# Converting W2 during the attention part, with six conversions per weight load instead of four

## The chip, the cores and the metric

The kernel runs on all eight cores of one Trainium2 chip. Each core does the same work on other data, without talking to the others. The metric is the device time of the slowest core, in microseconds (us).

## The reference

For x of 4 batches x 2048 tokens x 2048 features the reference computes, cut to what matters:

```
xn = layernorm(x)
q, k, v = xn@Wq.T+bq (16 heads), xn@Wk.T+bk (8 heads), xn@Wv.T+bv (8 heads); rotary on q, k
qp, kp  = [sin(p), cos(p)]/sqrt(128), p = normalized(q or k) @ R.T        (per head)
s  = (per token: sum over heads of qp.kp times v) @ Wo.T + bo
h  = fwht(silu(xn@W1.T) * (xn@W3.T))          (8192 hidden features)
out = x + s * silu(h@W2.T)
```

The attention sum runs over heads inside one token, so that there is no product between tokens.

## The kernel before

Core c takes batch c // 2 and half of the heads (its queries, attention over all 2048 tokens), then 1024 tokens of its own for the rest. All matmuls are bf16; the weights lie in HBM as float32.

**Attention**, four chunks of 512 tokens. A chunk has a layer norm (`emit_ln_chunk`, its input comes over SP's queue), and then six projection jobs, numbered 0 to 5: two for Q, two for K, two for V. Job k multiplies the chunk with one weight tile of 128 x 8192, which lies in WA (even k) or WB (odd k), and load k brings that tile from HBM in one DMA of POOL's queue (`emit_p1g`, line 350; 2 MB in SBUF). The DMA changes float32 to bf16 on the way. Load k + 2 is issued when job k has let go of its buffer. Jobs 1 to 5 of the next chunk are interleaved with the head mixing of the present one: for each of four token tiles, DVE computes the 64 head products (`p3a`, line 751), POOL mixes four heads (`p3p`, lines 771 to 781) and DVE the other four (`p3m`), PE transposes the mix (`p4tr`, line 645), and then comes the next job (`p1t`, line 375; job 5 is `p1tv`, line 433). In POOL's program the order is: load 0, load 1, load 2, load 3, mix of tile 0, load 4, mix of tile 1, load 5, mix of tile 2, mix of tile 3. So POOL's mix of a tile stands behind the wait of the load ahead of it.

**Conversions.** W1, W3 and W2 are used twice, once for each 512 of the own tokens. `emit_casts` (line 338) therefore writes a bf16 copy of them to HBM (W1Bd, W3Bd, W2Bd), in 96 DMAs from HBM to HBM, each of 2 MB in and 1 MB out, all on POOL's queue, ahead of their use. Every load of chunks 1 to 3 is followed by up to four conversions, until 64 are issued (all of W1 and W3): 24, 24 and 16 in the three chunks. The 32 conversions of W2 come later, one for each step of the first pass over W1 and W3.

**Output projection** (`p4t`, line 839): four column blocks dc = 0 to 3. The tiles of Wo are loaded into WA and WB in turn (`emit_p4g`, line 316), the first two during the last chunk's mixing, the others when PE has let go of the buffer.

**Feed-forward**, two passes (oc2 = 0, 1) over 512 tokens each: layer norm, 32 steps over W1 and W3 (`p5g` loads them, lines 969 and 975; `p5t` multiplies, lines 994 and 999), a Hadamard transform with its first stage inline and the others through HBM (lines 1084 to 1140), 32 steps over W2 (`p7g`, `p7t`, line 1206). The load of a step waits for the buffer and for `tk.tok("dwe")`, the count of all conversions issued so far. In pass 0 that includes the conversion of the step before:

```
tk.wait(g, "pl", wcons[s1_], tk.tok("dwe"))
tk.inc(g.dma_start(...W1Bd...), s1_, 16)
...
emit_casts(g, kmax=1)
```

In the profile POOL's DMA queue is q0, SP's q1 and ACT's q10.

Of the kernel before, what the change touches and what calls it, by code (L numbers as in the profile page):

```python
# [10 lines left out]
BF16 = mybir.dt.bfloat16  # L11
# [49 lines left out]
def build_program(t_own=TOWN, t_batch=TBATCH, t_chunk=512, debug=False):  # L61
    nc = bass.Bass("TRN2", target_bir_lowering=False)
# [33 lines left out]
    dbg = {}  # L96
    if debug:
# [12 lines left out]
    tk = TK(nc, ctx, [  # L110
        "dxa", "dxb", "dwa", "dwb", "dwc", "dwd", "dcst", "dh", "dh2", "dh3",
        "dh4", "dh5", "dwe", "dbg",
        "do0", "do1", "do2", "do3", "xr0", "xr1", "xr2", "xr3", "pe", "dv", "ac", "po",
    ])
# [14 lines left out]
    WA = sb("WA", [128, 8192], BF16)  # L129
    WB = sb("WB", [128, 8192], BF16)  # L130
# [175 lines left out]
    pool_prev = [None]  # L306

    p4evt = {}

    def emit_p4g(blk, dc):  # L310
        buf, sem = (WA, "dwa") if dc % 2 == 0 else (WB, "dwb")

        def p4g(g, dc=dc, buf=buf, sem=sem):
            tk.wait(g, "pl", tk.tok("dbg"))
            tk.wait(g, "pl", wcons[sem])
            tk.inc(g.dma_start(
                bass.AP(buf, 0, [[8192, 128], [1, 8192]]),
                bass.AP(WOT, dc * 128 * 8192, [[8192, 128], [1, 8192]]),
            ), sem, 16)
            p4evt[("w", dc)] = tk.tok(sem)  # L320
        blk.gpsimd(p4g)
# [5 lines left out]
    cast_list = [(wd, ws, j)  # L327
                 for ws, wd in ((W1T, W1Bd), (W3T, W3Bd), (W2T, W2Bd))
                 for j in range(32)]
    cast_ptr = [0]  # L330

    def emit_casts(g, kmax=6, limit=96):
        for _ in range(kmax):
            if cast_ptr[0] >= min(len(cast_list), limit):
                return
            wd, ws, j = cast_list[cast_ptr[0]]
            cast_ptr[0] += 1
            tk.inc(g.dma_start(
                bass.AP(wd, j * 128 * 4096, [[4096, 128], [1, 4096]]),
                bass.AP(ws, j * 128 * 4096, [[4096, 128], [1, 4096]]),  # L340
            ), "dwe", 16)

    def emit_p1g(blk, c, ji):
        evt = evts[c]
        wd, bs, ob, oc = jobs[ji]
        buf, sem = (WA, "dwa") if ji % 2 == 0 else (WB, "dwb")

        def p1g(g, buf=buf, sem=sem, wd=wd, oc=oc, ji=ji, evt=evt):
            tk.wait(g, "pl", wcons[sem])
            tk.inc(g.dma_start(  # L350
                bass.AP(buf, 0, [[8192, 128], [1, 8192]]),
                bass.AP(wd, oc * 128 * 8192, [[8192, 128], [1, 8192]]),
            ), sem, 16)
            evt[("w", ji)] = tk.tok(sem)
            if c > 0:
                emit_casts(g, kmax=4, limit=64)
        blk.gpsimd(p1g)

    def emit_p1t(blk, c, ji):
# [93 lines left out]
    for ac in range(n_ac):  # L453
# [206 lines left out]
        with BLK() as blk:  # L660
            for ts in range(NT):
# [97 lines left out]
                if nxt is not None:  # L759
                    emit_p1t(blk, nxt, ts + 1)  # L760
                elif ts < 2:
                    emit_p4g(blk, ts)
# [54 lines left out]

    pctx.close()
    actx0.close()

    attn_done = [tk.tok("dv"), tk.tok("ac"), tk.tok("po")]
    with BLK() as blk:
        bank_tok = {}
        for dc in range(4):
            buf, sem = (WA, "dwa") if dc % 2 == 0 else (WB, "dwb")
            if dc >= 2:
                emit_p4g(blk, dc)

            for r in range(NSUB):
                def p4t(t, dc=dc, r=r, buf=buf):  # L830
                    tk.wait(t, "pe", p4evt[("w", dc)], bank_tok.get(r % 4), *attn_done)
                    bank = P[r % 4]
                    t.matmul(bank[:, :], ONES[:, :], BOs[:, dc * 512:(dc + 1) * 512],
                             start=True, stop=False)
                    last = None
                    for m in range(16):
                        lhsT = bass.AP(MIXT, r * t_batch + m,
                                       [[HQL * t_batch, 128], [16, 128]])
                        last = t.matmul(bank[:, :], lhsT,  # L839
                                        buf[:, m * 512:(m + 1) * 512],  # L840
                                        start=False, stop=(m == 15))
                    p4evt[("mm", dc, r)] = tk.inc(last, "pe")
                blk.tensor(p4t)

                if r % 2 == 0:
                    def p4v(v, dc=dc, r=r):
                        tk.wait(v, DVE, p4evt[("mm", dc, r)])
                        tk.wait(v, DVE, tk.tok("dv"))
                        bank_tok[r % 4] = tk.inc(v.tensor_copy(
                            bass.AP(SBf, r * DM + dc * 512, [[NSUB * DM, 128], [1, 512]]),  # L850
                            P[r % 4][:, :]), "dv")
                    blk.vector(p4v)
                else:
                    def p4a(a, dc=dc, r=r):
                        tk.wait(a, ACT, p4evt[("mm", dc, r)])
                        tk.wait(a, ACT, tk.tok("ac"))
                        bank_tok[r % 4] = tk.inc(a.copy(
                            bass.AP(SBf, r * DM + dc * 512, [[NSUB * DM, 128], [1, 512]]),
                            P[r % 4][:, :]), "ac")
                    blk.scalar(p4a)  # L860

            def p4w(t, dc=dc, sem=sem):
                pass
            wcons[sem] = tk.tok("pe")

    p4b_done = [tk.tok("pe"), tk.tok("dv"), tk.tok("ac")]
    mixt_ctx.close()

    if debug:
# [18 lines left out]
    for oc2 in range(n_oc):  # L888
# [69 lines left out]
        with BLK() as blk:  # L958
            upt = {}
            for gb in range(32):  # L960
# [3 lines left out]
                def p5g(g, gb=gb, b1=b1, s1_=s1_, b3=b3, s3_=s3_):  # L964
                    tk.wait(g, "pl", tk.tok("dbg"), *out_slot_tok, *xres_slot_tok)
                    tk.wait(g, "pl", xb_cons_dv[0], xb_cons_dv[1],
                            xb_cons_ac[0], xb_cons_ac[1])
                    tk.wait(g, "pl", wcons[s1_], tk.tok("dwe"))
                    tk.inc(g.dma_start(
                        bass.AP(b1, 0, [[8192, 128], [1, 4096]]),  # L970
                        bass.AP(W1Bd, gb * 128 * 4096, [[4096, 128], [1, 4096]]),
                    ), s1_, 16)
                    upt[("w1", gb)] = tk.tok(s1_)
                    tk.wait(g, "pl", wcons[s3_])
                    tk.inc(g.dma_start(
                        bass.AP(b3, 0, [[4096, 128], [1, 4096]]),
                        bass.AP(W3Bd, gb * 128 * 4096, [[4096, 128], [1, 4096]]),
                    ), s3_, 16)
                    upt[("w3", gb)] = tk.tok(s3_)
                    emit_casts(g, kmax=1)  # L980
                blk.gpsimd(p5g)

                for al in range(2):
# [180 lines left out]
        with BLK() as blk:  # L1164
# [3 lines left out]
            for dh_ in range(2):  # L1168
# [13 lines left out]
                for gb in range(16):  # L1182
                    buf, sem = (WA, "dwa") if gb % 2 == 0 else (WB, "dwb")
# [167 lines left out]
```

How the kernel before makes its waits and increments, by code:

```python
    def inc(self, instr, name, n=1):  # L43
        self.cnt[name] += n
        instr.then_inc(self.h[name], n)
        return (name, self.cnt[name])
# [4 lines left out]
    def wait(self, eng, ek, *toks):  # L51
        for t in toks:
            if t is None:
                continue
            name, v = t
            if v > 0 and self.waited.get((ek, name), 0) < v:
                eng.wait_ge(self.h[name], v)
                self.waited[(ek, name)] = v
```

## Time and profile before

| what | value |
|---|---|
| median of 2 runs | 3551.93 us (3456.53 and 3647.32) |
| the profiled execution | 3452.99 us |
| its span, slowest core (6) | 3451.3 us; the eight cores 3424.9 to 3451.3 |
| PE, DVE, ACT, POOL busy | 61%, 34%, 22%, 17% |
| attention | to 1341 us |
| output projection | 1341 to 1470 us |
| feed-forward, steps over W1 and W3, pass 0 / pass 1 | 1524 to 2083 / 2557 to 3031 us |

The span runs from the first to the last instruction of a core. The busy share of an engine is an average over parts with different limits. What an edit does is read from the part that it touches.

### The profile page before, as it was taken

What the parts mean: (1) busy time and instruction counts of PE and PEld (TensorE: products, weight loads), DVE (VectorE), ACT (ScalarE), POOL (GpSimd) and SP (SyncE); (2) the same over time, 40 slices, a digit from 0 to 9 for tenths busy, and PEclk for the clock granted to TensorE, in tenths of its full rate; (3) what the DMA queues carried; (4) which work ended last, traced back from release to release, by engine and by line L of the source; (5) the groups of instructions that cost most, each with busy time, mean ns of one, the idle gap of its engine ahead of it and who ended that gap; (6) DMA issues with size and microseconds to landing.
All of it is one profiled execution on the core that took longest, in us unless ns stands there. A gap on an engine that the chain in (4) does not pass through costs nothing.

```text
span 3451.3 us, 27810 instructions; the slowest of 8 cores (3424.9 to 3451.3 us)
## 1 busy us (share of the span) xinstructions
PE 2094.9 (61%) x9426; PEld 952.4 (28%) x9600; DVE 1156.8 (34%) x3388; ACT 758.8 (22%) x852; POOL 587.5 (17%) x635
## 2 busy tenths in 40 slices
PE   0934451643344104938988883198739999932987
PEld 0321121212111102513433330043314444400433
DVE  2144882686468794021111113201121111132011
ACT  4252125215311311242222220000042222200000
POOL 0212460355046342000000000000000000000000
PEclk9966665765667656969999995599959999955999
DMA  6588999999893110247777776835334444468453
GB/s 134 99 122 122 128 120 147 141 123 130 129 123 58 28 22 7 43 121 196 195 195 203 200 200 129 219 135 173 131 112 165 159 175 161 157 128 213 146 166 127
DMA packets 134091, 472.74 MB, mean 137 GB/s; under 512 B 11584, under 2 KB 93504, under 8 KB 97600
## 3 DMA queue, kind: packets, MB, share of 16 engines
q0 software_dynamic: 41152, 361.90, 49.8%
q1 hardware_dynamic: 50432, 75.50, 7.7%
q10 hardware_dynamic: 42368, 33.56, 4.0%
q8 instruction: 78, 1.28, 0.2%
q14 instruction: 61, 0.50, 0.1%
HBM read 589.55 MB, written 142.61 MB: 212 GB/s over the span
## 4 chain that ended last, share of the span: by engine, by line
PE 41%; DMA 26%; DVE 10%; POOL 9%; ACT 8%; issue 4%; ACTq 1%; DVEq 0%; POOLq 0%; SPq 0%
DMA W2Bd<-W2T 13%; PE p L1206 12%; PE p L375 7%; PE p L994 7%; PE p L999 7%; DMA U<-S 4%; DMA XBb<-XBAT 3%; PE p L839 3%; POOL PSCR L771 3%; DVE TMP L751 3%; DVE U L1093 3%; POOL PSCR L773 2%; PE p L433 2%; DMA S<-U 2%; POOL PSCR L776 1%
## 5 line engine op out<-in xcount | busy, mean ns | idle before, releaser
L1020 DVE TENSOR_TENSOR U<-GT,p 128x512 bf16<-128x512 bf16 x128 | 88.0, 688 | 843.5 <-ACT GT L1012 843.5
L1012 ACT ACT_TABLE_LOAD x128 | 164.2, 1283 | 771.6 <-PE p L999 761.0
L1206 PE MATMUL p<-WA,U 128*128 128x512 bf16 x1004 | 233.7, 389 | 144.2 <-DMA U<-S 124.8
L645 PE MATMUL pT<-IDENTs,SBf 128*128 128x128 bf16 x128 | 16.2, 307 | 448.2 <-POOL SBf L781 304.2
L994 PE MATMUL p<-XNT,WA 128*128 128x512 bf16 x1002 | 247.4, 400 | 58.0 <-DMA W3A<-W3Bd 43.3
L751 DVE SCALAR_TENSOR_TENSOR TMP<-QP,KP 128x128 bf16<-128x128 bf16 x1024 | 228.3, 286 | 117.9 <-POOL SBf L781 90.7
L994 PE MATMUL p<-XNT,WB 128*128 128x512 bf16 x1004 | 236.7, 386 | 22.6 <-DMA W3B<-W3Bd 11.9
L1206 PE MATMUL p<-WB,U 128*128 128x512 bf16 x1004 | 229.1, 384 | 8.3 <-DMA WB<-W2Bd 7.2
L999 PE MATMUL p<-XNT,W3A 128*128 128x512 bf16 x1004 | 230.4, 379 | 1.1
L999 PE MATMUL p<-XNT,W3B 128*128 128x512 bf16 x1002 | 229.6, 379 | 1.2
L1238 DVE TENSOR_TENSOR TMPR<-SBf,GT 128x512 bf16<-128x512 bf16 x32 | 13.6, 425 | 598.6 <-ACT GT L1221 595.3
L375 PE MATMUL p<-WA,XNT 128*128 128x512 bf16 x746 | 189.4, 408 | 3.8 <-issue 3.4
L1221 ACT ACT_TABLE_LOAD x4 | 5.1, 1283 | 794.1 <-PE p L1206 794.1
L1206 PEld LDWEIGHTS p<-WA,U 128*128 128x128 bf16 x1024 | 101.6, 100 | 272.4 <-issue 158.2
L771 POOL TENSOR_TENSOR PSCR<-VB,ROWS 128x1024 bf16<-128x1024 bf16 x64 | 129.6, 2025 | 173.0 <-DVE TMP L751 165.8
L994 PEld LDWEIGHTS p<-XNT,WA 128*128 128x128 bf16 x1024 | 103.4, 102 | 194.3 <-issue 88.6
L1084 PE MATMUL p<-U,BLK64b 128*128 128x512 bf16 x126 | 70.7, 575 | 123.5 <-DMA U<-S 95.8
L994 PEld LDWEIGHTS p<-XNT,WB 128*128 128x128 bf16 x1024 | 100.7, 99 | 150.5 <-issue 36.6
L645 PEld LDWEIGHTS pT<-IDENTs,SBf 128*128 128x128 bf16 x128 | 12.4, 138 | 454.7 <-issue 454.7
L1206 PEld LDWEIGHTS p<-WB,U 128*128 128x128 bf16 x1024 | 101.0, 99 | 131.8 <-issue 13.7
L999 PEld LDWEIGHTS p<-XNT,W3A 128*128 128x128 bf16 x1024 | 100.3, 98 | 120.8
L999 PEld LDWEIGHTS p<-XNT,W3B 128*128 128x128 bf16 x1024 | 100.2, 98 | 120.9
(160 smaller groups left out, 2805.0 us busy)
## 6 DMA issues: line engine op xcount, KB each, us to landing
W1Bd<-W1T POOLq DMA_DIRECT2D x32, 1024.0 KB, 78.7
W3Bd<-W3T POOLq DMA_DIRECT2D x32, 1024.0 KB, 71.7
WA<-W1Bd POOLq DMA_DIRECT2D x32, 1024.0 KB, 6.7
W3A<-W3Bd POOLq DMA_DIRECT2D x32, 1024.0 KB, 9.3
W2Bd<-W2T POOLq DMA_DIRECT2D x32, 1024.0 KB, 15.2
WB<-W1Bd POOLq DMA_DIRECT2D x32, 1024.0 KB, 6.7
W3B<-W3Bd POOLq DMA_DIRECT2D x32, 1024.0 KB, 8.7
WA<-W2Bd POOLq DMA_DIRECT2D x32, 1024.0 KB, 5.1
```

Of the source, the lines that this page charges most:

```text
L375: last = t.matmul(bank[:, :], XNT[:, k * t_chunk + ts * 128: k * t_chunk + (ts + 1) * 128], buf[:, k * 512:(k + 1) * 512], start=False, st ...
L433: last = t.matmul(bank[:, :], XNT[:, k * t_chunk + ts * 128: k * t_chunk + (ts + 1) * 128], WB[:, k * 512:(k + 1) * 512], start=False, sto ...
L751: ins = v.scalar_tensor_tensor(ATMP[:, j * 128:(j + 1) * 128], qsl, 1.0 / 64.0, ksl, op0=ALU.mult, op1=ALU.mult, accum_out=ROWS[:, 96 + h ...
L771: tk.inc(g.tensor_tensor(PSCR[:, :], vfull, abb, op=ALU.mult), "po")
L839: last = t.matmul(bank[:, :], lhsT, buf[:, m * 512:(m + 1) * 512], start=False, stop=(m == 15))
L994: last = t.matmul(pu[:, :t_chunk], b1[:, k * 256 + al * 128: k * 256 + (al + 1) * 128], XNT[:, k * t_chunk:(k + 1) * t_chunk], start=(k == ...
L999: last = t.matmul(pl_[:, :t_chunk], b3[:, k * 256 + al * 128: k * 256 + (al + 1) * 128], XNT[:, k * t_chunk:(k + 1) * t_chunk], start=(k = ...
L1012: upt[("silu", a_)] = tk.inc(a.activation(GT[:, (a_ % 2) * 512:(a_ % 2) * 512 + t_chunk], pu[:, :t_chunk], AF.Silu), "ac")
L1020: upt[("gate", a_)] = tk.inc(v.tensor_tensor(U[:, a_ * t_chunk:(a_ + 1) * t_chunk], GT[:, (a_ % 2) * 512:(a_ % 2) * 512 + t_chunk], pl_[:, ...
L1084: ins = t.matmul(bank[:, :], BLK64[:, :], U[:, ch * 512:(ch + 1) * 512], start=True, stop=True)
L1093: fw[("e64", ch)] = tk.inc(v.tensor_copy(U[:, ch * 512:(ch + 1) * 512], bank[:, :]), "dv")
L1206: last = t.matmul(bank[:, :], U[:, a_ * t_chunk + ts * 128: a_ * t_chunk + (ts + 1) * 128], buf[:, al * 1024 + dc * 512: al * 1024 + (dc + ...
```

## The change

- After each load of chunks 1 to 3 up to six conversions follow instead of four, and the limit of 64 is gone: all 96 are issued in the attention part, 36, 36 and 24 in the three chunks. In chunk 3 they follow loads 0 to 3, and none follows loads 4 and 5.
- The first pass over W1 and W3 issues no conversion any more, so that its wait on `dwe` has nothing new to wait for after the first step.
- In the output projection blocks 2 and 3 get two buffers of their own, WOA and WOB, in the space that the attention's buffers leave. Their loads wait for the end of the attention instead of for blocks 0 and 1.

```
-    def emit_p4g(blk, dc):
-        buf, sem = (WA, "dwa") if dc % 2 == 0 else (WB, "dwb")
+    p4wbuf = [None, None]
+    def emit_p4g(blk, dc, extra=()):
+        if dc < 2:
+            buf, sem = (WA, "dwa") if dc == 0 else (WB, "dwb")
+        else:
+            buf, sem = p4wbuf[dc - 2], ("dwc" if dc == 2 else "dwd")
...
-            tk.wait(g, "pl", tk.tok("dbg"))
+            tk.wait(g, "pl", tk.tok("dbg"), *extra)
...
-    def emit_casts(g, kmax=6, limit=96):
+    def emit_casts(g, kmax=6):
         for _ in range(kmax):
-            if cast_ptr[0] >= min(len(cast_list), limit):
+            if cast_ptr[0] >= len(cast_list):
...
             if c > 0:
-                emit_casts(g, kmax=4, limit=64)
+                emit_casts(g)
...
+    p4wbuf[0] = p4ctx.enter_context(nc.sbuf_tensor("WOA", [128, 8192], BF16))
+    p4wbuf[1] = p4ctx.enter_context(nc.sbuf_tensor("WOB", [128, 8192], BF16))
...
             if dc >= 2:
-                emit_p4g(blk, dc)
+                emit_p4g(blk, dc, extra=tuple(attn_done))
...
                     upt[("w3", gb)] = tk.tok(s3_)
-                    emit_casts(g, kmax=1)
```

The change moves instructions on POOL alone. The first place is POOL around loads 2 and 3 of chunk 1 and the mix that follows them; before:

```order
L350 DMA WA<-WKT 128x8192 [waits pe]
L338 DMA W1Bd<-W1T 32x16384 x4
L357 UNCONDITIONAL_BRANCH
L350 DMA WB<-WKT 128x8192 [waits pe]
L338 DMA W1Bd<-W1T 32x16384 x4
L357 UNCONDITIONAL_BRANCH
L771 TENSOR_TENSOR PSCR<-VB,ROWS 128x1024 [waits dv,ac,po]
```

And in the changed kernel, whose lines stand 4 further down here, the same place of POOL:

```order
L354 DMA WA<-WKT 128x8192 [waits pe]
L342 DMA W1Bd<-W1T 32x16384 x6
L361 UNCONDITIONAL_BRANCH
L354 DMA WB<-WKT 128x8192 [waits pe]
L342 DMA W1Bd<-W1T 32x16384 x6
L361 UNCONDITIONAL_BRANCH
L775 TENSOR_TENSOR PSCR<-VB,ROWS 128x1024 [waits dv,ac,po]
```

Two more conversions stand ahead of every load and of every mix. The second place is POOL from the last loads of Wo to the second step of pass 0; before:

```order
L316 DMA WA<-WOT 128x8192 [waits pe]
L321 UNCONDITIONAL_BRANCH
L316 DMA WB<-WOT 128x8192 [waits pe]
L981 UNCONDITIONAL_BRANCH
L969 DMA WA<-W1Bd 128x4096 [waits dv,ac,pe,dwe]
L975 DMA W3A<-W3Bd 128x4096
L338 DMA W2Bd<-W2T 32x16384
L981 UNCONDITIONAL_BRANCH
L969 DMA WB<-W1Bd 128x4096 [waits pe,dwe]
L975 DMA W3B<-W3Bd 128x4096
L338 DMA W2Bd<-W2T 32x16384
```

And the same place of POOL in the changed kernel:

```order
L320 DMA WOA<-WOT 128x8192 [waits dv,ac,po]
L325 UNCONDITIONAL_BRANCH
L320 DMA WOB<-WOT 128x8192
L991 UNCONDITIONAL_BRANCH
L980 DMA WA<-W1Bd 128x4096 [waits dv,ac,pe,dwe]
L986 DMA W3A<-W3Bd 128x4096 [waits pe]
L991 UNCONDITIONAL_BRANCH
L980 DMA WB<-W1Bd 128x4096
L986 DMA W3B<-W3Bd 128x4096 [waits pe]
```

The W2 conversions are gone from between the steps, and with them the wait on `dwe` (the conversions' semaphore) from the second step on; the loads of WOA and WOB wait for the attention's last instructions on DVE, ACT and POOL and no longer for PE.

## Rows read from the trace of the kernel before

**Rows 1.** Busy time by stretch: PE, PEld, DVE, ACT, POOL, PEclk, DMA share, GB/s
```profile
295.00:512.00 217.00, 109.13 (x477) 45.99 (x483) 166.11 (x659) 40.32 (x58) 118.64 (x106) 0.73 0.94 122
...
1524.00:2083.00 559.00, 482.44 (x2080) 210.84 (x2120) 88.30 (x128) 124.92 (x132) 51.99 (x98) 0.94 0.77 198
2557.00:3031.00 474.00, 457.42 (x2083) 208.21 (x2123) 88.30 (x128) 124.91 (x132) 34.69 (x66) 0.98 0.43 162
```

**Rows 2.** DMA queues, 185 to 1070 us: packets, MB, share of the 16 engines
```profile
q0 software_dynamic: 5664, 104.86, 92.4%
```

**Rows 3.** PE in order of time, jobs and transposes: start, duration, [idle before <-releaser]
```profile
351.33 0.58 PE L371 MATMUL p<-BKs,ONESs 1*128 1x512 bf16 x1 [1.74 <-ACT QB L396]
...
396.59 0.58 PE L371 MATMUL p<-BKs,ONESs 1*128 1x512 bf16 x1 [1.74 <-ACT KB L396]
...
483.44 0.58 PE L430 MATMUL p<-BVs,ONESs 1*128 1x512 bf16 x1 [4.80 <-ACT VB L420]
...
1067.86 0.58 PE L371 MATMUL p<-BVs,ONESs 1*128 1x512 bf16 x1 [1.74 <-ACT KB L396]
...
1103.77 1.01 PE L645 MATMUL pT<-IDENTs,SBf 128*128 128x128 bf16 x8 [17.86 <-POOL SBf L781]
1109.21 0.58 PE L430 MATMUL p<-BVs,ONESs 1*128 1x512 bf16 x1 [4.43 <-ACT VB L420]
```

**Rows 4.** POOL in order of time: loads 2 to 5 of chunk 1, load 4 of chunk 3
```profile
311.67 0.56 POOL L350 DMA_DIRECT2D WA<-WKT  x1 [121.49 <-PE p L375]
...
327.18 0.56 POOL L350 DMA_DIRECT2D WB<-WKT  x1 [12.98 <-PE p L375]
...
369.81 0.60 POOL L350 DMA_DIRECT2D WA<-WVT  x1 [21.36 <-PE p L375]
...
414.62 0.60 POOL L350 DMA_DIRECT2D WB<-WVT  x1 [20.93 <-PE p L375]
...
997.71 0.60 POOL L350 DMA_DIRECT2D WA<-WVT  x1 [21.51 <-PE p L375]
```

**Rows 5.** DMA issues: us to landing; those at 327, 370, 415, 998, 108
```profile
WB<-WKT POOLq DMA_DIRECT2D x1, 2048.0 KB, 53.3
...
WA<-WVT POOLq DMA_DIRECT2D x1, 2048.0 KB, 61.2
...
WB<-WVT POOLq DMA_DIRECT2D x1, 2048.0 KB, 68.6
...
WA<-WVT POOLq DMA_DIRECT2D x1, 2048.0 KB, 59.4
...
WA<-WKT POOLq DMA_DIRECT2D x1, 2048.0 KB, 15.4
```

**Rows 6.** Line 338, the four conversions behind load 1 of chunk 1
```profile
L338 POOL DMA_DIRECT2D W1Bd<-W1T x4: 493/501/504, 188.2 to 189.7; - x4
...
DMA to landing us min/median/max: 81.0/96.2/108.7
```

**Rows 7.** Waits: engine, line <- releaser: us in total, times, longest
```profile
POOL WB L969 <- DMA W2Bd<-W2T: 244.1, 16, 16.3
```

**Rows 8.** POOL in order of time: first load of W1, pass 0 and 1
```profile
1523.77 0.53 POOL L969 DMA_DIRECT2D WA<-W1Bd  x1 [116.69 <-DVE XNbf L243]
...
2557.03 0.53 POOL L969 DMA_DIRECT2D WA<-W1Bd  x1 [87.67 <-DVE XNbf L243]
```

**Rows 9.** The chain that ended last: last first-stage store of either pass
```profile
2082.49 4.73 DMA S<-U
...
3030.64 4.53 DMA S<-U
```

**Rows 10.** DMA issues of the first step of pass 0: us to landing
```profile
W3A<-W3Bd POOLq DMA_DIRECT2D x1, 1024.0 KB, 10.1
...
W2Bd<-W2T POOLq DMA_DIRECT2D x1, 1024.0 KB, 16.1
```

**Rows 11.** PE in order of time: first matmul of block 2, output projection
```profile
1405.92 0.38 PE L833 MATMUL p<-BOs,ONESs 1*128 1x512 bf16 x1
```

More of the change, by code:

```diff
@@ L308, in build_program, with p4g @@
     p4evt = {}
-    def emit_p4g(blk, dc):
-        buf, sem = (WA, "dwa") if dc % 2 == 0 else (WB, "dwb")
-        def p4g(g, dc=dc, buf=buf, sem=sem):
-            tk.wait(g, "pl", tk.tok("dbg"))
+    p4wbuf = [None, None]
[4 more added lines that the diff above has]
+            buf, sem = p4wbuf[dc - 2], ("dwc" if dc == 2 else "dwd")
+        def p4g(g, dc=dc, buf=buf, sem=sem, extra=extra):
+            tk.wait(g, "pl", tk.tok("dbg"), *extra)
             tk.wait(g, "pl", wcons[sem])
@@ L819, in build_program @@
     actx0.close()
+    p4ctx = contextlib.ExitStack()
+    p4wbuf[0] = p4ctx.enter_context(nc.sbuf_tensor("WOA", [128, 8192], BF16))
+    p4wbuf[1] = p4ctx.enter_context(nc.sbuf_tensor("WOB", [128, 8192], BF16))
     attn_done = [tk.tok("dv"), tk.tok("ac"), tk.tok("po")]
@@ L824, in build_program @@
         for dc in range(4):
-            buf, sem = (WA, "dwa") if dc % 2 == 0 else (WB, "dwb")
+            if dc < 2:
+                buf, sem = (WA, "dwa") if dc == 0 else (WB, "dwb")
+            else:
+                buf, sem = p4wbuf[dc - 2], ("dwc" if dc == 2 else "dwd")
             if dc >= 2:
-                emit_p4g(blk, dc)
+                emit_p4g(blk, dc, extra=tuple(attn_done))
             for r in range(NSUB):
@@ L866, in build_program @@
     p4b_done = [tk.tok("pe"), tk.tok("dv"), tk.tok("ac")]
+    p4ctx.close()
     mixt_ctx.close()
```

## The prediction

> **What bounds the kernel now.** I read the busy time by stretch first, since the change touches two stretches of different kind. In the mixing of chunk 1 (295 to 512 us) no engine is full: DVE, the busiest, works 166 of 217 us. But the DMA share is 0.94 [rows 1]. Over all of chunks 1 to 3, from 185 to 1070 us, POOL's queue q0 alone fills 92.4% of the 16 DMA engines' time [rows 2]. So the place to which the change moves work has next to no free DMA time.
>
> The second question is who waits for whom there. In PE's rows the jobs of chunk 1 start at 351.33 (job 2), 396.59 (job 3) and 483.44 (job 5), after short waits that ACT ends [rows 3]. They go by the mixing, at 45 us a step: job 3 less job 2 is 45.3, and the gates of loads 4 and 5 are 44.8 apart (369.81, 414.62) [rows 4]. The loop is: PE finishes a job, POOL issues a load, mixes a tile, PE transposes it, ACT copies, PE does the next job. Beside it stands the queue. Load 3, issued at 327.18, lands 53.3 us later, load 4 61.2 and load 5 68.6 us after issue [rows 4, 5]. That is at 380.5, 431.0 and 483.2: steps of 50.5 and 52.2 us, longer than the loop's 45. Load 2 landed about 22 us ahead of its job, load 3 16 us ahead of it, load 5 0.2 us ahead [rows 3 to 5]. ACT is named as the releaser of job 5, but the load had only just come. The slack of the queue is used up exactly once in each chunk, at job 5; the queue recovers while the next layer norm is worked on. Both limits are within a few us of each other, and the change lengthens one of them.
>
> In the first pass over W1 and W3 the profile shows the reverse: PE is busy 482 of 559 us, against 457 of 474 in the second pass, which has the same work without conversions [rows 1]. POOL waits for the conversion of the step before, 244.1 us in 16 waits for WB alone, 15 us each [rows 7]. There the conversion is what comes last.
>
> **The price of a conversion in the attention part.** Between the landings of loads 3, 4 and 5 the queue brings one load and four conversions. A load with nothing ahead of it takes 15.4 us [rows 5]. (50.5 - 15.4)/4 = 8.8 and (52.2 - 15.4)/4 = 9.2, so 9.0 us for one conversion. The nearest rows on either side: in the first step of pass 0 the W2 conversion is issued 0.52 us after the W3 load and lands after 16.1 us where that lands after 10.1 [rows 10], which leaves 16.1 + 0.5 - 10.1 = 6.5 us for it. In chunk 1's layer norm ten transfers (two loads, eight conversions, at 0.50 us each) are issued within 5 us, and the last, issued at 189.7, lands 108.7 us on [rows 6]: (108.7 + 5 - 2 x 15.4)/8 = 10.4 us, with SP's loads beside them. I take 9.0, since 20 of the 32 stand in steps like those of loads 3 to 5, and since the bytes of SP's loads don't grow with them. The ends 6.5 and 10.4 stay for the range.
>
> The Trainium skill (DMA: Bandwidth & Descriptors, section Bandwidth, its measured table) gives 6.15 us for a DMA of 1 MB, on one core alone. By the Trainium skill's HBM Reference, section Specifications (TRN2), each core of a pair has some 358 GB/s; a conversion reads 2.1 MB and writes 1.05 MB, which by that page gives an estimate of 8.8 us. The rows, with all eight cores at work, side with the second page (8.8 and 9.2). By the first the conversions would cost 32 x 6.15 = 197 us, and the whole time, by the sum below, would be 3523 us.
>
> **Part 1, more conversions in chunks 1 to 3.** With six behind a load a step of the queue is 15.4 + 6 x 9.0 = 69.4 us against the loop's 45. From job 2 of chunk 1 on, PE waits for the load in nearly every step, and its idle row there will name the DMA and no longer ACT. Since the queue then never runs empty, the sum can go by the queue alone. Load 4 of chunk 3 is behind all conversions. It lands at 997.71 + 59.4 = 1057.1 [rows 4, 5]. The change puts 32 x 9.0 = 288 us ahead of it. Against this stands idle time of the queue that now gets filled: it was empty from 298.4 (189.7 + 108.7, rows 6) to load 2's issue at 311.67, 13.3 us [rows 4]. So load 4 lands at 1057.1 + 288 - 13.3 = 1331.8, and job 4 starts there, 264 us later than its 1067.86 [rows 3].
>
> The queue was late then, and the loop early, so a piece is won back. Load 5 of chunk 3 has no conversion ahead and is there by 1347. Between job 4 and job 5 before lay 41.4 us, which went by the mixing. Now the mixing of tile 3 is nearly done: job 3 began one step (69.4) earlier, at 1262, its 18.2 us (351.33 to the gate at 369.81, less the issue) release the mix of tile 2 at about 1281, 21 us; DVE's next products add 15, POOL's mix of tile 3 23 more, which ends at about 1340. Job 4 ends at 1331.8 + 18.2 = 1350.0, and the transpose and ACT's copies take the same 5.4 us as before (1103.77 to 1109.21, rows 3). Job 5 starts at 1355.4 instead of 1109.2: +246 us. Behind job 5 comes nothing that the change touches in the attention, and q0 is nearly idle there, so all 246 us go to the end.
>
> The two added issues per gate take POOL 2 x 0.50 us [rows 6] ahead of its mix. In steps where the load is late by 20 us and more they lie under that wait. If the cover went, 16 gates would cost 16 us.
>
> **Part 2, the first pass over W1 and W3.** From its first load to its last first-stage store: 2082.49 - 1523.77 = 558.7 us in pass 0, 3030.64 - 2557.03 = 473.6 in pass 1 [rows 8, 9]. POOL's program for the two is now the same. What is late next is what is late in pass 1, PE itself at a granted clock of 0.98 (2.4 GHz nearly throughout). Gain 85.1 us. The hops behind it don't change.
>
> **Part 3, the buffers of Wo.** PE went into block 2 at 1405.92 without an idle mark [rows 11]: the load had landed already. Its earlier issue gains nothing. Its price is nothing either: POOL waits for tokens that PE's first matmul of block 0 waits for as well, and nothing is queued behind on POOL before the layer norm ends. Bound from both sides: 2 us.
>
> **The sum.** +246 - 85 = +161 us. The profiled execution took 3452.99 us for a span of 3451.3; 3453 + 161 = **3614 us**. The two runs shown are 3456.53 and 3647.32 with their median at 3551.93. The profiled execution lies at the lower one, and the forecast is made against it. A measurement of this kernel can tell about 2%, 69 us, from no change.
>
> **Rivals.**
> *A. The conversions hide (faster).* They move from a place where they are waited for to one where PE, DVE and POOL set the pace. It decides at the price at which the queue keeps up with the loop: 15.4 + 6c = 45, c = 4.9 us. Then only part 2 is left: 3453 - 85 = 3368 us. For it speaks that PE's waits in chunk 1 name ACT. Against it: no row shows a conversion under 6.5 us, and the queue already loses 5 to 7 us a step with four. 3 in 100.
> *B. Cheap conversions.* If the price is pass 0's 6.5 us, a queue step is 54.4 us, still above 45: load 4 lands at 1057.1 + 208 - 13.3 = 1251.8, job 5 starts 23.6 us later at 1275.4, +166, net +81: 3534 us. For it: six in a row hand over to a load less often. Against: the share is already above 0.9 with four, so little is there to be packed closer. 10 in 100, half of it within 2%.
> *C. The queue is full and POOL is held.* Before, at most ten transfers were outstanding, and each still issued in 0.50 us [rows 6]. Now, at load 3 of chunk 1, about 18 are. If POOL had to wait until ten are left, it would be free at about 378 instead of 331, job 2 would start near 400, and each chunk would lose 23 us on top: +69, 3683 us. No row speaks for it; none reaches as far. 9 in 100.
> My forecast has 78 in 100.
>
> **How the numbers follow.** The likeliest case gives 3614. Its ends by price are 3534 (6.5) and, with 10.4, +45 more: 3659. C reaches to 3683. The range is 3534 to 3690; outside lie A and the half of B that is cheaper still. Faster by over 2% is A alone, 0.03. Within 2% (up to 3522) is half of B, 0.05. Slower 0.92.
>
> **What would show it right or wrong.** Right: the wait for the DMA stands in PE's rows at jobs 2 to 5 of chunks 1 and 2 and jobs 2 to 4 of chunk 3; landings of successive loads are 69 us apart; the DMA share is near 1.0 until about 1330 us; job 5 of chunk 3 starts near 1355; the first pass over W1 and W3 takes 474 us and no conversion stands in it; each issue still takes 0.50 us. The price is wrong if the landings are 55 or 78 us apart. The forecast is wrong as a whole if the jobs keep their 45 us, or if POOL's issues grow long. C would show as idle time of POOL ahead of a conversion.

## The result and the profile after

The changed kernel is slower: the ratio of its time to that of the kernel before is 1.052, 95% interval 1.0504 to 1.0536. Its profiled execution has a span of 3624.5 us on the slowest core (core 4), against 3438.6 us for the same core before: +186 us. From the slowest core before (core 6, 3451.3 us) to the slowest after it is +173 us. The forecast was 3614 us, +161 on the profiled execution before. The interval amounts to 174 to 185 us on the 3449.56 us median of before. (Some executions of either kernel run several per cent longer on the cores of one die, six of the 11 shown of the changed kernel, so that their median is 3704.62 us; the ratios use the others, here 3623.77 to 3637.48 us, and the rows of traces are of cores that were not slowed.)

The busy time by stretch, changed kernel, core 4, with the columns of [rows 1]:

```profile
295.00:620.00 325.00, 116.36 (x570) 52.17 (x568) 166.81 (x677) 59.67 (x78) 120.40 (x118) 0.67 1.00 124
...
1400.00:1589.00 189.00, 9.48 (x104) 8.16 (x104) 157.81 (x654) 32.91 (x42) 67.16 (x57) 0.52 0.06 12
1787.00:2263.00 476.00, 460.53 (x2125) 208.33 (x2122) 88.32 (x128) 124.91 (x132) 34.51 (x66) 0.98 0.43 162
2735.00:3209.00 474.00, 460.43 (x2128) 208.66 (x2128) 88.32 (x128) 124.91 (x132) 34.54 (x66) 0.98 0.43 162
```

The reader is to see two things. DVE has the same 166 to 167 us of work in the mixing of chunk 1, but the stretch is 325 us long and not 217, with a DMA share of 1.00. And pass 0 over W1 and W3 (third row) now looks like pass 1 (fourth row): the conversions are gone from it. The second row is the mixing behind job 5 of chunk 3, in which the DMA engines are nearly idle (share 0.06).

PE in order of time, changed kernel, the jobs that answer to [rows 3]:

```profile
354.07 0.58 PE L375 MATMUL p<-BKs,ONESs 1*128 1x512 bf16 x1 [5.69 <-DMA WA<-WKT]
...
424.05 0.58 PE L375 MATMUL p<-BKs,ONESs 1*128 1x512 bf16 x1 [26.71 <-DMA WB<-WKT]
...
493.70 0.58 PE L375 MATMUL p<-BVs,ONESs 1*128 1x512 bf16 x1 [27.80 <-DMA WA<-WVT]
...
563.72 0.58 PE L434 MATMUL p<-BVs,ONESs 1*128 1x512 bf16 x1 [50.96 <-DMA WB<-WVT]
...
1349.14 0.58 PE L375 MATMUL p<-BVs,ONESs 1*128 1x512 bf16 x1 [26.42 <-DMA WA<-WVT]
...
1371.58 0.58 PE L434 MATMUL p<-BVs,ONESs 1*128 1x512 bf16 x1 [4.43 <-ACT VB L424]
```

Jobs 2 to 5 of chunk 1 are 70 us apart and each waits for its load. The last row is job 5 of chunk 3, for which the load was there; its releaser is ACT again. On the same core it started at 1109.93 before, so the attention part lost 262 us.

POOL in order of time, loads 3 to 5 of chunk 1, with the conversions behind load 4:

```profile
325.04 0.56 POOL L354 DMA_DIRECT2D WB<-WKT  x1 [12.03 <-PE p L379]
...
373.08 0.60 POOL L354 DMA_DIRECT2D WA<-WVT  x1 [25.86 <-PE p L379]
373.68 2.92 POOL L342 DMA_DIRECT2D W1Bd<-W1T  x6
...
442.21 0.60 POOL L354 DMA_DIRECT2D WB<-WVT  x1 [46.03 <-PE p L379]
```

And the DMA issues at these three times, us to landing, as in [rows 5]:

```profile
WB<-WKT POOLq DMA_DIRECT2D x1, 2048.0 KB, 98.8
...
WA<-WVT POOLq DMA_DIRECT2D x1, 2048.0 KB, 120.4
...
WB<-WVT POOLq DMA_DIRECT2D x1, 2048.0 KB, 121.3
```

The landings are at 423.8, 493.5 and 563.5: steps of 69.7 and 70.0 us, against 50.5 and 52.2 with four conversions. Six conversions are issued in 2.92 us, 0.49 each, so POOL is not held by the long queue; its waits of 26 and 46 us are for PE, which waits for the load.

### The profile page after: what moved, and what is told of

It is laid out like the page before. It is cut to its first block, busy times and chain, and to the rows that moved or that the text cites. A ratio compares the mean times of both kernels' runs of the same rounds, so it can differ in the third digit from the quotient of the medians.

```text
span 3624.5 us, 27954 instructions; the slowest of 8 cores (3596.3 to 3624.5 us)
## 1 busy us (share of the span) xinstructions
PE 2086.1 (58%) x9600; PEld 950.4 (26%) x9600; DVE 1107.4 (31%) x3388; ACT 758.8 (21%) x852; POOL 569.2 (16%) x635
## 4 chain that ended last, share of the span: by engine, by line
PE 53%; DMA 13%; another core or an unknown queue 9%; DVE 8%; ACT 7%; POOL 5%; issue 3%; ACTq 1%; DVEq 0%; POOLq 0%; SPq 0%
PE p L1004 12%; PE p L1009 12%; PE p L1216 12%; PE p L379 8%; DMA U<-S 4%; PE p L849 3%; DMA XBb<-XBAT 2%; DVE U L1103 2%; POOL PSCR L775 2%; DMA XBa<-XBAT 2%; PE p L437 2%; DMA WA<-WKT 2%; DVE TMP L755 2%; DMA S<-U 1%
## 5 line engine op out<-in xcount | busy, mean ns | idle before, releaser
L1004 PE MATMUL p<-XNT,WA 128*128 128x512 bf16 x1024 | 236.4, 385 | 18.0 <-DMA W3A<-W3Bd 18.0
L980 POOL DMA_DIRECT2D WA<-W1Bd x32 | 16.9, 527 | 690.5 <-PE p L930 366.7
```

What stands on the lines that cost most here:

```text
L1004: last = t.matmul(pu[:, :t_chunk], b1[:, k * 256 + al * 128: k * 256 + (al + 1) * 128], XNT[:, k * t_chunk:(k + 1) * t_chunk], start=(k == ...
```

## The experiments

**The buffers of Wo alone.** The kernel before with WOA and WOB, all conversions as they were:

```
+            buf, sem = p4wbuf[dc - 2], ("dwc" if dc == 2 else "dwd")
...
                 emit_casts(g, kmax=4, limit=64)
```

> The kernel before with the two buffers of Wo alone (WOA, WOB); four conversions per load, limit 64, the W2 conversions stay in the first pass. My theory (the queue of the attention part takes the time): PE went into block 2 without an idle mark before, so this alone gives 0 us, within 3 us. Rival (the new buffers or their wait cost part of the 179 us): 10 us or more slower. The two loads should land well ahead of blocks 2 and 3 (measured in the changed kernel: 16.1 and 26.3 us after issue).

Measured: ratio 0.9995, interval 0.9969 to 1.002. Part 3 of the change is worth nothing, as forecast.

**The conversions alone.** Six per load and none in pass 0, with the old buffers of Wo:

```
-                emit_casts(g, kmax=4, limit=64)
+                emit_casts(g)
...
-                    emit_casts(g, kmax=1)
```

> The kernel before with six conversions per load and all 96 in the attention part, but the old buffers for Wo. My theory: the same as the changed kernel, ratio 1.052 within 0.002 (about 3629 us). Rival (part of the loss comes from the Wo buffers): clearly below 1.050.

Measured: ratio 1.0514, interval 1.0435 to 1.0593, against 1.052 for the whole change. So the loss comes with the conversions.

**No conversion of W2.** The steps over W2 read the bf16 copy of W1, so that this kernel leaves out 32 conversions:

```
-                    emit_casts(g, kmax=1)
...
-                            bass.AP(W2Bd, (dh_ * 16 + gb) * 128 * 4096,
+                            bass.AP(W1Bd, (dh_ * 16 + gb) * 128 * 4096,
```

> The kernel before without any conversion of W2; the steps over W2 read the bf16 copy of W1 instead (same sizes), so the last product of this kernel is of other weights and the time is that of 64 conversions. It isolates the gain of the first pass. My theory: 80 to 85 us faster (3365 to 3370 us), since pass 0 then equals pass 1 (475 us instead of 559), and the attention is as before. Rival (the gain of pass 0 depends on what lies ahead, or PE is slower there): 40 to 60 us. With it the attention part of the changed kernel costs 179 + this gain, about 260 us, or 8.1 us for each conversion moved.

Measured: ratio 0.971, interval 0.9655 to 0.9766, a gain of 81 to 119 us. Pass 0, core 0, by stretch:

```profile
1528.00:2001.00 473.00, 457.20 (x2082) 208.19 (x2123) 88.25 (x128) 124.94 (x132) 34.56 (x66) 0.98 0.44 163
```

Up to pass 0 this kernel runs as the one before (first load of W1 at 1528.06, against 1527.42 on core 0 before), and pass 0 takes the 473 us of pass 1. Its span on core 0 is 75 us shorter. The ratio's centre, 100 us, lies 25 us beyond that and 15 beyond my 85, which is inside the interval; where the rest lies the runs don't tell.

**Five conversions per load.** 80 in the attention part, 16 in pass 0:

```
-                emit_casts(g, kmax=4, limit=64)
+                emit_casts(g, kmax=5, limit=80)
```

> The kernel before with five conversions per load, limit 80 (30, 30, 20 in the three chunks); 16 W2 conversions stay in pass 0. Theory 1 (a full queue, each added conversion costs its own time): landings of successive loads of chunks 1 and 2 60 us apart, load 4 of chunk 3 lands near 1195 us, job 5 starts near 1219, +110; pass 0 gains half of what it gained without W2 conversions, 45 us; ratio about 1.019. Price per conversion (60 - 50.5) = 9.0 if the step of four told it rightly, 9.7 if the changed kernel's steps of 70 do. Theory 2 (POOL held with more than ten transfers outstanding): a step longer than 60, and POOL's issues above 0.50 us.

Measured: 3528.69 us in the profiled execution, another run 3530.39 (two others took 3586.54 and 3749.22), with 3452.87 to 3463.38 for the seven shortest of 13 runs of the kernel before on that chip: 65 to 78 us slower, about 1.021 where 1.019 was expected. Two runs are too few for an interval; the argument rests on the trace. PE in order of time, core 0, jobs 4 and 5 of chunk 1 and of chunk 3:

```profile
449.44 0.58 PE L371 MATMUL p<-BVs,ONESs 1*128 1x512 bf16 x1 [14.94 <-DMA WA<-WVT]
510.27 0.58 PE L430 MATMUL p<-BVs,ONESs 1*128 1x512 bf16 x1 [37.10 <-DMA WB<-WVT]
...
1199.80 0.58 PE L371 MATMUL p<-BVs,ONESs 1*128 1x512 bf16 x1 [20.60 <-DMA WA<-WVT]
1222.08 0.58 PE L430 MATMUL p<-BVs,ONESs 1*128 1x512 bf16 x1 [4.43 <-ACT VB L420]
```

The step is 60.8 us where four conversions gave 51.4 (mean of the two) and six 69.9. So each conversion put in costs 9.4 and 9.1 us. Job 5 of chunk 3 came at 1222 (1219 expected). The cost grows in proportion to the conversions, as theory 1 has it; theory 2, a POOL that is held, wanted issues above 0.50 us, and five took 2.45 us, 0.49 each.

**Own semaphore for the conversions of pass 0.** Same DMAs in the same order, but no load of W1 waits for the conversion before it:

```
-                    emit_casts(g, kmax=1)
+                    emit_casts(g, kmax=1, sem="dwf")
...
-                        tk.wait(g, "pl", wcons[sem], tk.tok("dwe"))
+                        tk.wait(g, "pl", wcons[sem], tk.tok("dwe"), tk.tok("dwf"))
```

> The kernel before with the W2 conversions in pass 0 as before, but counted on a semaphore of their own, on which only the loads of the W2 steps wait. The same DMAs at the same places of the queue, without the wait of POOL on the conversion of the step before. Theory 1 (the wait cost pass 0, not the bytes): DMA work of pass 0 is 0.77 x 559 = 430 us, less than PE's 474, so pass 0 takes 475 to 490 us and the gain is 70 to 85 us, ratio 0.977 to 0.980. Theory 2 (the queue's order costs it: two loads and a conversion, 2 x 5 + 9.7 us or so, stand in the queue per step of 14.8 us): pass 0 about 20 x 32 = 630 us or at least the 559 of before, ratio 1.00 or more.

Measured: ratio 0.9934, interval 0.9885 to 0.9982; neither theory's time, though the second had the right mechanism. By stretch, core 0, pass 0 and 1:

```profile
1520.00:2065.00 545.00, 477.22 (x2085) 210.46 (x2127) 88.30 (x128) 124.91 (x132) 52.24 (x98) 0.95 0.97 203
2539.00:3011.00 472.00, 457.51 (x2085) 208.46 (x2126) 88.31 (x128) 124.94 (x132) 34.69 (x66) 0.98 0.43 163
```

The wait is gone and pass 0 is only 11 to 15 us shorter than the 555 to 559 of before. Instead the DMA share rose from 0.77 to 0.97. My 430 us of DMA work took the share for a measure of bytes; it is time in which packets are under way, and that time stretched. The queue itself now holds PE: with a share of 0.97, nearly all of the 545/32 = 17.0 us per step is DMA work, and PE needs 14.8. So 32 conversions do not hide in pass 0 even without the wait.

**No bf16 copies.** Every load converts on the way:

```
-                emit_casts(g, kmax=4, limit=64)
+                pass
...
-                        bass.AP(W1Bd, gb * 128 * 4096, [[4096, 128], [1, 4096]]),
+                        bass.AP(W1T, gb * 128 * 4096, [[4096, 128], [1, 4096]]),
```

(and the same for W3 and W2.)

> No bf16 copies at all: every load of W1, W3 and W2 reads the float32 weights and converts on the way, as the loads of the attention weights do. The attention part then has no conversions beside its loads. Theory 1 (mine): without conversions the mixing sets the pace of the attention and the layer norms lose their wait for SP's loads (38 us for one of 1 MB beside a full queue, 7 us without), so the attention ends 100 us or more earlier than in the kernel before; a load of 2 MB in SBUF cost 11.6 us more per queue step in the changed kernel, so 1 MB costs 5.8 to 7.7 us here, two of them 12 to 15 us against a step of 14.8 us of PE: the passes stay within 30 us of pass 1. Total 3250 to 3320 us. Rival (the passes become bound by the loads, since each reads twice the bytes): attention the same 100 us earlier, but 60 us and more lost in each of the two passes over W1 and W3 and the two over W2, total 3400 us or more.

Measured: ratio 1.0142, interval 1.0088 to 1.0195: the rival, if with smaller losses than it gave. Core 0 by stretch, jobs of chunk 1, then pass 0 and pass 1:

```profile
295.00:453.00 158.00, 62.72 (x261) 25.81 (x263) 123.01 (x491) 22.03 (x33) 84.00 (x70) 0.69 0.22 44
1454.00:1981.00 527.00, 472.11 (x2083) 210.21 (x2123) 88.25 (x128) 124.92 (x132) 34.88 (x66) 0.95 0.79 145
...
2513.00:3034.00 521.00, 466.26 (x2082) 208.05 (x2123) 88.24 (x128) 124.91 (x132) 34.82 (x66) 0.97 0.81 147
```

Wo starts at 1270.5 on core 0, against 1343.9 before. That is all that the 64 conversions cost in the attention part: 73 us, not the 100 that I expected, and most of it in the layer norms (job 5 of chunk 1 to job 0 of chunk 2 takes 106 us, before 124); the jobs are 44 us apart instead of 45. Each pass over W1 and W3 takes about 50 us more than the 474 us of a pass without conversions (pass 0 is still 30 us shorter than with them, 527 against 557 on core 0), and the steps over W2, by POOL's loads, take 55 and 62 us more. A step of a pass is 527/32 = 16.5 us, more than the 12 to 15 us that I had reckoned for its two loads. The share is 0.79, so that the queue is not full as in the attention; whether bytes or the delay from issue to landing holds PE here was not separated.

**The W2 conversions in the tail.** The changed kernel with four conversions and limit 64 again, and 32 where the DMA engines stood idle:

```
-                emit_casts(g)
+                last = c == 3 and ji == 5
+                emit_casts(g, kmax=6 if last else 4, limit=96 if last else 64)
...
             p4evt[("w", dc)] = tk.tok(sem)
+            emit_casts(g, kmax=(8, 6, 0, 12)[dc])
```

> The changed kernel with the W2 conversions at another place: four conversions per load and 64 in chunks 1 to 3 as before, then 6 behind load 5 of chunk 3, 8 behind the first load of Wo, 6 behind the second and 12 behind the loads of WOA and WOB, where the DMA share was 0.11 to 0.17. My theory: the jobs keep their 45 us and the times of the kernel before (job 5 of chunk 3 near 1110, Wo near 1342), pass 0 takes 475 us, the last 12 conversions end near 1490 and slow the layer norm behind Wo by 5 us at most: ratio 0.970 to 0.980 (about 3370 us). Rival (PE at work, or the layer norm's loads, suffer from the conversions at whatever place): ratio 0.985 or more, Wo longer than its 130 us or the layer norm longer than 54 us.

Measured: ratio 0.9765, interval 0.9718 to 0.9812: faster than both kernels, and as my theory said. Whether it is 2% faster than the kernel before the interval leaves open. Core 4 by stretch, the mixing of chunk 3, Wo, and pass 0:

```profile
1135.00:1335.00 200.00, 9.48 (x104) 8.16 (x104) 170.30 (x670) 34.32 (x43) 81.03 (x75) 0.50 0.76 93
1339.00:1470.00 131.00, 128.16 (x544) 74.36 (x544) 11.07 (x16) 30.11 (x33) 6.95 (x14) 0.98 0.99 125
1529.00:2002.00 473.00, 460.59 (x2128) 208.64 (x2126) 88.30 (x128) 124.91 (x132) 34.60 (x66) 0.98 0.44 163
```

The first two stretches in the kernel before, core 4:

```profile
1135.00:1335.00 200.00, 9.48 (x104) 8.16 (x104) 171.31 (x671) 35.75 (x45) 73.11 (x63) 0.53 0.10 21
1339.00:1470.00 131.00, 128.28 (x544) 74.40 (x544) 11.07 (x16) 30.46 (x33) 1.12 (x2) 0.97 0.16 33
```

The same 32 conversions, the same bytes, and no engine works longer but POOL, which issues them: Wo with a full queue beside it takes its 131 us. Wo starts at 1339.4, pass 0 takes 473 us. The layer norm between them is 7 us longer, since SP's first load took 11.6 us beside the last conversions instead of 4.8. The placement uses the change's buffers of Wo, whose loads go ahead of the last 12 conversions; with the old buffers it was not tried.

**Fewer conversions in the layer norms.** Two and none behind loads 0 and 1, the rest pushed back. The diffs against the kernel with the W2 conversions in the tail, and the first, with two there:

```
-                last = c == 3 and ji == 5
-                emit_casts(g, kmax=6 if last else 4, limit=96 if last else 64)
+                emit_casts(g, kmax=8 if (c == 3 and ji == 5) else (2, 2, 4, 4, 4, 4)[ji])
...
-            emit_casts(g, kmax=(8, 6, 0, 12)[dc])
+            emit_casts(g, kmax=(9, 7, 0, 16)[dc])
```

> As the kernel with the W2 conversions in the tail, but in chunks 1 to 3 only two conversions (not four) follow loads 0 and 1, which run during the layer norm; 8 follow load 5 of chunk 3, 9 and 7 the first two loads of Wo, 16 the loads of WOA and WOB. My theory: the queue is empty for part of each layer norm, SP's loads land sooner (38 us for one of 1 MB beside a full queue), and each chunk's layer norm gets 10 to 15 us shorter (from job 5 to job 0 of the next chunk 124 us with four, 106 us with no conversion at all); the mixing stays at 45 us. Total 30 to 45 us less than with four: ratio to the kernel before 0.962 to 0.970. Rival (the conversions pushed on to the tail now end after the layer norm behind Wo and hold up the first load of W1): what the chunks gain is lost there, ratio 0.975 or more.

With none behind loads 0 and 1, and the last 12 in pass 0 on a semaphore of their own:

```
-            emit_casts(g, kmax=(8, 6, 0, 12)[dc])
+            emit_casts(g, kmax=(9, 8, 0, 15)[dc])
...
+                    emit_casts(g, kmax=1, sem="dwf")
```

> As the kernel with two conversions behind loads 0 and 1, but with none there; 16, 16 and 20 in chunks 1 to 3, 9, 8 and 15 beside Wo, and the last 12 in the first 12 steps of pass 0, on a semaphore that only the W2 steps wait for. My theory: the layer norms go to 106 us from job 5 to job 0 (54 us less in three chunks than with four), but each conversion in pass 0 costs about 2.2 us (the kernel with its own semaphore took 544 us for 32 of them against 474), 26 us for 12: net 20 to 30 us less than with four, ratio 0.967 to 0.972, no better than two. Rival: the conversions of pass 0 are hidden where only 12 are left, ratio 0.960 or less.

Measured: ratios 0.9799 (0.975 to 0.9849) and 0.978 (0.9734 to 0.9826). The first rival is right, and my own theory of the second missed too (0.967 to 0.972): pass 0 took 494 us, so its 12 conversions cost 21 us, near the 26 expected, but the first load of W1 came late again. PE and POOL in order of time, core 0, with two: the start of Wo and the first load of W1:

```profile
1316.23 0.58 PE L844 MATMUL p<-BOs,ONESs 1*128 1x512 bf16 x1 [2.53 <-ACT MIXT L660]
...
1546.73 0.57 POOL L981 DMA_DIRECT2D WA<-W1Bd  x1 [221.15 <-DVE XNbf L243]
```

The attention gained (Wo at 1316 and 1284), but the layer norm behind Wo gave it back: from Wo to the first load of W1 now lie 231 and 235 us instead of 190. The releaser of that load, with two, is still the layer norm, not a conversion, so my rival's words had the wrong link: the late conversions hold up SP's input loads. The chain that ended last, SP's first load in that layer norm, core 0, with two; it took 38.8 us:

```profile
1447.10 38.82 DMA XBaf<-XOWN
```

And PE, the first transposes behind it:

```profile
1493.48 1.86 PE L259 MATMUL pTf<-IDENTs,XNaf 128*128 128x128 bf16 x16 [48.48 <-DVE XNaf L243]
```

In the kernel with four per load the same idle time was 21.28 us.

**How many are left for pass 0.** As the one with none behind loads 0 and 1, but 10 or 5 instead of 15 behind WOA and WOB, so 17 or 22 in pass 0:

```
-            emit_casts(g, kmax=(9, 8, 0, 15)[dc])
+            emit_casts(g, kmax=(9, 8, 0, 10)[dc])
```

> As the kernel with no conversion behind loads 0 and 1, but 10 instead of 15 behind the loads of WOA and WOB, and 17 instead of 12 in pass 0. Theory (DMA work is conserved: what is taken out of the attention comes back at the first load of W1, which waits for all conversions of W1 and W3 and those ahead of them in the queue): that load came 235 us after the start of Wo with 15, 190 us with 12 in a queue that was free before; five conversions less at 9.7 us bring it to about 190; each of the five costs about 1.9 us in pass 0 (494 us with 12, 472 with none). Net 44 - 10 = 34 us less than with 15: about 3350 us, ratio 0.967 to 0.971, and so 5 to 10 parts in a thousand below the kernel with four conversions per load and the rest in the tail. Rival (pass 0 has no room for 17): pass 0 over 515 us, ratio 0.975 or more.

> The same with 5 behind the loads of WOA and WOB and 22 in pass 0. Theory: the first load of W1 has nothing left to gain but the slowing of the layer norm behind Wo (6 us), against 5 x 1.9 = 10 us more in pass 0: 0 to 6 us slower than with 10 and 17. Rival (the queue still was what the first load of W1 waited for with 10): faster by 10 us or more.

Measured: ratios 0.975 (0.9688 to 0.9811) and 0.9707 (0.9672 to 0.9743). The first load of W1 came at 1485.4 and 1466.4, and pass 0 took 508 and 522 us. With 10 that is neither my theory (190 us behind the start of Wo; it was 200) nor its rival (pass 0 over 515 us); on core 0 pass 0 ends 19 us earlier than with 15, where I had 34. The intervals overlap with that of the tail kernel, so the order of these two and it isn't settled by the times. Nor is the step from 10 to 5, for which I had 0 to 6 us of loss: the marks below are 5.5 us apart, on different cores, and the shortest runs are 3365.72 and 3364.11 us.

All marks in one table, in us (conversions in chunks 1 to 3 / in the tail, which is all from load 5 of chunk 3 to the end of Wo / in pass 0; the last column is the last first-stage store, to which [rows 9] belong, and behind which all these kernels but the direct one do the same work; in the one without W2 conversions, the weights differ):

| kernel, core | conversions | Wo starts | first W1 load | pass 0 ends |
|---|---|---|---|---|
| before, 4 | 64 / 0 / 32 | 1341.1 | 1524.5 | 2079.9 |
| changed, 4 | 96 / 0 / 0 | 1603.3 | 1787.0 | 2262.2 |
| five, 4 | 80 / 0 / 16 | 1456.1 | 1639.8 | 2154.3 |
| own semaphore, 0 | 64 / 0 / 32 | 1337.1 | 1520.4 | 2064.2 |
| W2 in the tail, 4 | 64 / 32 / 0 | 1339.4 | 1529.4 | 2001.3 |
| two in the norms, 0 | 56 / 40 / 0 | 1316.2 | 1546.7 | 2017.9 |
| none, 15, 0 | 44 / 40 / 12 | 1283.9 | 1518.6 | 2012.8 |
| none, 10, 0 | 44 / 35 / 17 | 1285.1 | 1485.4 | 1993.7 |
| none, 5, 4 | 44 / 30 / 22 | 1282.9 | 1466.4 | 1988.2 |
| without W2, 0 | 64 / 0 / 0 | 1344.3 | 1528.1 | 2000.7 |
| no copies, 0 | 0 / 0 / 0 | 1270.5 | 1454.0 | 1980.8 |

Differences of a few us in this table say nothing: the first job starts between 84.5 and 90.2 us in these traces, and the cores of one execution of the kernel before differ by up to 26 us in their spans. The kernel with none and 5 reaches the end of pass 0, with all 96 conversions, within 8 us of the one with no copies. That one is no floor, though, since its loads of W1 and W3 read float32. Its first W1 load at 1454.0 and a pass of 473 us would end at 1927, an estimate for conversions that cost nothing, 61 us before the 1988.2. How much of that another placement could win was not tried.

## Why the prediction was right, and where it was off

*What bounds the attention.* Right. Both limits, the 45 us of the loop and the queue, were read from the kernel before, and the queue's step of 51 grew to 60.8 and 69.9 with one and two conversions more, as 15.4 + 6 x 9.0 = 69.4 said.

*The price of a conversion* is the term that was mis-sized, though the step of six came out right. The two parts of it were each off, and hid each other: a load in a full queue does not take the 15.4 us of the load that was read as one alone. By the steps with four, five and six conversions a conversion adds 9.1 to 9.4 us, where 9.0 was forecast, which leaves 51.4 - 4 x 9.3 = 14 for the load. For the whole attention it comes to 9.5. Load 4 of chunk 3, POOL in order of time:

```profile
1231.21 0.60 POOL L354 DMA_DIRECT2D WA<-WVT  x1 [39.05 <-PE p L379]
```

It landed 117.7 us later, at 1348.9, where I had 1331.8. That is 1348.9 - 1057.1 + 13.3 = 305 us for 32 conversions, where 288 were forecast. (The queue of before was empty once more, for 3.2 us ahead of load 2 of chunk 3, which the forecast left out; with it the price is 9.6.) The rest is in the layer norms: the 20 conversions behind loads 2 to 5 at 9.2 us are 184, which leaves 121 us for the 12 behind loads 0 and 1, 10.1 each. That is near the 10.4 that the forecast had read in chunk 1's layer norm, and had kept for the end of its range instead of using it for these 12. By the share in the Trainium skill's HBM Reference, section Specifications (some 358 GB/s for each core of a pair), I had estimated 8.8 us, 7% less than the 9.5. The 6.15 us for 1 MB in the Trainium skill's DMA: Bandwidth & Descriptors, section Bandwidth, are for one core alone and for a transfer from HBM to SBUF, and a conversion reads 2 MB and writes 1 MB; no price read in these runs is lower than the 6.5 of [rows 10]. How much of the 9.5 is the eight cores' company was not tried: all kernels here ran on eight.

*What is won back at the end of chunk 3* was right: from job 4 to job 5 22.4 us (1349.14 to 1371.58), 23.6 forecast.

*The attention as a whole:* +262 against +246. The difference is the price: 305 - 288 = 17 us, less 1 us at the end of chunk 3.

*Pass 0.* POOL and the chain, the changed kernel: first load of W1, then the last first-stage store:

```profile
1786.98 0.53 POOL L980 DMA_DIRECT2D WA<-W1Bd  x1 [182.13 <-DVE XNbf L243]
```

```profile
2262.16 4.25 DMA S<-U
```

475.2 us, 473.6 forecast. The gain on this core is 80 us, since its pass 0 before had taken 555.4; the 85 were core 6's. Sum on core 4: +262 - 80 = +182, of the +186 seen, where the forecast had +161. Both terms were off in the same direction, 16 and 5 us. That the forecast looks nearer to the +173 between the slowest cores is luck: the kernel before was measured there on core 6, whose span is 13 us longer than core 4's.

*The buffers of Wo:* 0, as forecast, by a run of their own.

*The rivals.* A (the conversions hide) and B (6.5 us) fall by the 70 us steps. C (POOL is held) falls by the 0.49 us issues: by issues and landings 16 transfers were outstanding behind load 3 of chunk 1 (the forecast said 18) and 18 behind load 4, against 11 at most before. It falls as well by steps that grow in proportion. What A had right is the thought behind it: the conversions do hide, if they are put where the queue is empty. The forecast did not ask where that is, though the trace of before shows it (a DMA share of 0.10 in the last mixing and 0.16 beside Wo).

## What to carry to other kernels

Work that only needs DMA bandwidth was nearly free here where the queue was empty, and dear where engines idled beside a full queue. So read the DMA share of the stretch that receives it, and reckon its price from the steps between successive landings of a full queue, not from a transfer alone. The transfers of POOL's queue landed in the order of their issue, so each added one made every load behind it late, and a loop that had 0.2 us of slack paid in full. Whether conversions on another queue than the loads would have spared them was not tried. The cheapest place tried for the 32 conversions of W2 was the mixing of the last chunk and the output projection, where they cost 7 us, against 262 us in the three chunks. Beyond what these places hold, moving transfers mostly shifted the wait.

## What I had not expected

- The DMA share is not a measure of work: in pass 0 it was 0.77 with a wait between conversions and 0.97 without, for the same bytes and nearly the same time (559 and 545 us). A share of 0.77 was no promise of 23% of room.
- Loads from float32, with no conversions beside them, cost the passes over W1 and W3 some 50 us each. The copies are worth making: the attention won only 73 us, and pass 0 another 30, when they were left out.
- The conversions beside a layer norm are cheap while the mixing still sets the pace: 124 us with eight, 106 with none, so 2.3 us each. In the changed kernel, where PE waits for the queue in the mixing too, they cost their full 10.1. What was saved there came back for the most part elsewhere: in the layer norm behind Wo when the queue had to be emptied late, or in pass 0, where 22 of them cost 522 - 473 = 49 us, 2.2 each.
